# Another order of the score units and of TensorE's step in a fused attention loop

### What is the reference?

```python
# x: (2, 1024, 512), 32 heads of 16, float32
q, k = rotary(x @ wq.T), rotary(x @ wk.T)
scores = einsum('bqhd,bkhd->bhqk', q, k) * 16 ** -0.5
scores = where(causal, scores, -1e30)
x = layernorm(x + (softmax(scores) @ (x @ wv.T)) @ wo.T)
nx = x * rsqrt(mean(x * x) + 1e-5) * ln_w
x = layernorm(x + (silu(nx @ gate.T) * (nx @ up.T)) @ down.T)   # inner width 1792
```

### What was edited?

MAX_UNITS is listed in a new order, in which long and short units alternate more; ORDER, TensorE's sequence for a step, is another one, with the same counts of "m", "s" and "p"; and VectorE transposes the maxima before its fourth unit and not before its fifth.

```diff
-MAX_UNITS = [(qb, c, min(BLK, (qb + 1) * P - c * BLK)) for qb in reversed(range(QB))
-             for c in reversed(range(qb // 4 + 1))]
-TURN_AT = 4
+MAX_ORDER = ((4, 0), (2, 0), (4, 1), (1, 0), (5, 0), (5, 1), (6, 1), (7, 1), (3, 0), (6, 0), (7, 0), (0, 0))
+MAX_UNITS = [(qb, c, min(BLK, (qb + 1) * P - c * BLK)) for qb, c in MAX_ORDER]
+TURN_AT = 3
...
-ORDER, PV_LATE = "smmspmsmpsmmspmsmmspsmmspm", 2
+ORDER, PV_LATE = "mmspmsmmspmsmpsmmspsmmspms", 2
+assert sorted(MAX_ORDER) == [(qb, c) for qb in range(QB) for c in range(qb // 4 + 1)]
```

### What does the profiler show before the change?

One profiled execution on the slowest core, in us unless ns is written; L12 is line 12 of the kernel. 1 busy time (PEld: TensorE's weight loads), 2 busy tenths in 40 slices (PEclk: granted clock), 3 DMA queues, 4 the chain that ended last, 5 costly groups with the idle time before them and its releaser, 6 DMA issues.

```text
span 1156.0 us, 22835 instructions
## 1 busy us (share of the span) xinstructions
PE 1087.2 (94%) x8224; PEld 766.8 (66%) x8224; DVE 791.1 (68%) x1873; ACT 515.6 (45%) x919; POOL 110.8 (10%) x211
## 2 busy tenths in 40 slices
PE   7999869999999999999989899999999999999996
PEld 5788634555555555555445688887888788888885
DVE  5555578898888888888982655647564665646444
ACT  4122106777777777777765432332313231233220
POOL 1235410000000000000000100100010000000001
PEclk9999967999999999999989899999999999999999
DMA  6786644434443433334656210012001020000000
GB/s 240 233 254 219 190 143 120 108 78 81 80 86 79 84 77 76 75 76 80 170 154 196 61 67 1 1 56 77 14 1 55 1 91 1 1 1 37 0 0 36
DMA packets 60310, 98.20 MB, mean 85 GB/s; under 512 B 9536, under 2 KB 26432, under 8 KB 60224
## 3 DMA queue, kind: packets, MB, share of 16 engines
q1 hardware_dynamic: 60224, 97.02, 31.3%
HBM read 58.46 MB, written 38.01 MB: 83 GB/s over the span
## 4 chain that ended last, share of the span: by engine, by line
PE 84%; DVE 6%; ACT 4%; DMA 2%; SPq 2%; issue 1%; POOL 1%; ACTq 0%; POOLq 0%; DVEq 0%
PE psum L1120 51%; PE psum L1219 13%; PE psum L1187 10%; PE psum L1173 7%; ACT probs L732 3%; PE psum L1196 2%; DVE psum L905 1%; DMA qk_parts<-rot_lo 1%; SPq L398 1%; DVE row_max L901 1%; PE psum L1310 1%; DMA sum_recip<-recip 1%; DVE res L1014 0%; DMA x_raw<-xT 0%; DVE x_lo L833 0%
## 5 line engine op out<-in xcount | busy, mean ns | idle before, releaser
L732 ACT ACTIVATE probs<-psum 128x512 f32<-128x512 f32 x576 | 312.6, 595 | 135.3 <-PE psum L1196 88.7
L905 DVE CUSTOM_DVE_ANT_0 psum<-psum,later 128x512 f32<-128x512 f32 (+3 forms) x512 | 240.5, 517 | 54.4 <-PE psum L1173 50.6
L1187 PE MATMUL psum<-q_st,k_st 50*128 50x512 f32 (+3 forms) x768 | 157.8, 429 | 27.6 <-ACT probs L732 25.8
L1219 PE MATMUL psum<-probs,v_pair 128*32 128x256 f32 (+1 forms) x2816 | 174.0, 351 | 0.0
L1173 PE MATMUL psum<-k_st,q_st 48*128 48x512 f32 (+3 forms) x768 | 153.4, 427 | 11.2 <-DVE row_max L905 5.9
L901 DVE TENSOR_REDUCE row_max<-psum 128x2 f32<-128x1024 f32 x128 | 156.4, 1222 | 6.0 <-PE psum L1173 1.9
L997 DVE TENSOR_TENSOR hid<-psum,hid 128x512 f32<-128x512 f32 x56 | 38.7, 691 | 152.0 <-PE psum L1120 152.0
L1187 PEld LDWEIGHTS psum<-q_st,k_st 50*128 50x128 f32 x768 | 73.6, 188 | 84.8 <-ACT probs L732 74.7
L783 ACT ACTIVATE hid<-psum 128x512 f32<-128x512 f32 x56 | 33.5, 598 | 206.9 <-PE psum L1120 189.1
L1173 PEld LDWEIGHTS psum<-k_st,q_st 48*128 48x128 f32 x768 | 73.6, 192 | 74.7 <-DVE row_max L905 41.0
L1219 PEld LDWEIGHTS psum<-probs,v_pair 128*32 128x32 f32 x2816 | 79.7, 110 | 50.6 <-ACT probs L732 14.5
(11 more groups left out here) (109 smaller groups left out, 1568.0 us busy)
## 6 DMA issues: line engine op xcount, KB each, us to landing
qk_parts<-rot_hi SPq DMA_DIRECT2D x32, 512.0 KB, 5.2
q_st<-qk_parts SPq DMA_DIRECT2D x64, 192.0 KB, 4.4
k_st<-qk_parts SPq DMA_DIRECT2D x64, 192.0 KB, 4.8
qk_parts<-rot_lo SPq DMA_DIRECT2D x16, 512.0 KB, 5.7
attn_raw<-o_sb SPq DMA_DIRECT2D x64, 128.0 KB, 2.5
q_st<-m_turn SPq DMA_DIRECT2D x256, 2.0 KB
recip<-sum_recip SPq DMA_DIRECT2D x16, 256.0 KB
attn<-attn_raw SPq DMA_DIRECT2D x16, 256.0 KB
```

What stands on the lines that cost most here:

```text
L732: nc.scalar.activation(probs[:, n, :], st_ps[n % ST_RING], ACT.Exp, scale=SCALE)\
L905: ins = nc.vector.tensor_tensor_reduce(scores[:, h, 0:w], scores[:, h, 0:w], later[:, BLK - w:], 1.0, 2 * MASKED, ALU.add, ALU.max, own[:, ...
L1187: mm = nc.tensor.matmul(to[h], k_st[s][rows, kb * P:(kb + 1) * P], q_st[s][rows, q0 * P:(q0 + blocks) * P], start=True, stop=not cut)
L1219: mm = nc.tensor.matmul(o_ps[rows:rows + 2 * HD, cols:cols + count * P].rearrange("r (q x) -> r q x", x=P), v_pair[j % 2][:, kb, h, :], we ...
```

### What were the times without the change?

| what | value |
|---|---|
| median of 3 runs | 1158.69 us (1156.91 to 1159.81) |
| the profiled execution | 1157.76 us, span 1156.0 us |
| TensorE (PE) busy | 1087.2 us, 94% |
| VectorE (DVE) busy | 791.1 us, 68% |
| ScalarE (ACT) busy | 515.6 us, 45% |
| GpSimd (POOL) busy | 110.8 us, 10% |

### Did it help?

Change in run time: -1.1%.

| what | before | after |
|---|---|---|
| median, us | 1157.91 (1156.91 to 1159.81, 4 runs) | 1143.97 (1142.02 to 1151.08, 4 runs) |
| ratio | | 0.9889, 95% interval 0.9842 to 0.9936 |
| span of the profiled execution, us | 1156.0 | 1140.3 |
| a step of the loop, us | 14.00 | 13.57 |

The kernel became 13.9 us faster. In the profile after, L1175 are the "m" matmuls, L1189 and L1198 the "s" matmuls and masks, L1221 the "p" matmuls, L903 and L907 the reductions, L734 the exponentials, L891 the join.

The account below looks back on a forecast made before the run. VectorE and TensorE were taken to bound the loop step together, with 12.5 and 13.2 us of its 14.00 us busy; 30 steps x 0.5 us = 15 us off 1158.7 us gave 1143 us, range 1133 to 1156.

Parts of the forecast that it names:

- The term for a step: Attention loop, one step of two heads: 0.5 us off its 14.00 us as likeliest, over about 30 steps.
- a unit hides the making of the next one by its own length: VectorE's maxima: scores wait for the unit two before; reducing 1,024 columns takes 1.22 us, a 128-column unit's two 0.32 each.
- a VectorE that idles less: Attention loop: with short units between long ones, VectorE idles about 0.9 us a step instead of 1.5.
- Evenly spaced exponentials: Exponentials in the loop: spaced more evenly, so fewer scores stand close behind the last ones; no size of its own.
- nearly without a stall: TensorE in a loop step: following the new order, almost no stall, where 0.8 us of a step was idle before.
- Turning the maxima sooner only adds slack: VectorE's turn of the maxima: no time gained, as the step needing them starts after the copies in either order.
- The way to the other side: TensorE meets a value group over 1 us as VectorE runs dry: step 0.3 us longer, 1168 us; slower given 0.08.

### Why the time was right, and one reason behind it was not

**The time.** 1143 us was forecast, with 1133 to 1156 us as the range; 1143.97 us was measured, ratio 0.9889 (0.9842 to 0.9936). The sum was 30 steps of 0.5 us off 1158.7 us, which makes 1143.7. Measured are 0.40 us in a steady step (13.97 to 13.57 us), 11.75 us over the loop's 31 distances from one step to the next, and 3.9 us ahead of and behind them, which no term of the sum held. The term for a step was a quarter too large, and the uncounted ends made up for it. That the forecast came within 1 us is luck. That the steps in the middle become shorter, and by tenths of a microsecond each, held; the reason given for it did not.

**The main cause.** The step is shorter because TensorE loses less time to the ring of three PSUM banks, which hold the transposed scores until ScalarE has taken their exponentials. The next pair of transposed scores may be started only when the scores before have reached ScalarE (0.56 to 0.78 us after their start), one exponential has been taken (0.54 us) and TensorE has heard of it (0.11 us). Five of the nine distances between such starts equal this chain in either kernel, but not the same five. Before, they sum to 6.77 us, after to 6.37 us, while the other four take 7.23 and 7.20 us. TensorE itself, with no matmul running, stood 0.79 us a step for exponentials before and not at all after. With VectorE's work cut to less than half in both kernels (reductions over 64 or 128 columns), the steps stay at 13.97 and 13.57 us, so the 0.40 us are not VectorE's. With the exponentials halved, the steps fall to 13.28 and 13.02 us, so the exponentials cost both of them.

How the new order does it is in part a reading. It puts value groups behind the scores that come late, such as the unit of two parts, and short stretches behind those that come soon. Counted from the weight loads and not from the matmuls, though, the five distances fall by 0.20 us only, and the other four by 0.22, so what share each of the two has is not shown. And with halved exponentials 0.26 us of difference is left, of which no run tells how much is still the ring (weight loads waited 25.2 and 18.9 us for it in 300 us) and how much TensorE's own time.

**The step that failed: "a unit hides the making of the next one by its own length", and so the gain is a VectorE that idles less.** VectorE's idle time did fall, from (300 - 268.88) x 13.97 / 300 = 1.45 us a step to 1.15 us, where 0.9 us had been forecast. But it was a companion and not the cause: with its reductions cut to under half VectorE waited 171.1 us in 300 us of the kernel before, and the steady step was no longer and no shorter. VectorE's load tells only in the kernels that have one part of the change: 14.15 us a step with the new order of the maxima's units alone and 14.12 us with TensorE's new sequence alone, against 13.79 and 13.75 us with the cut reductions. There TensorE stands 0.61 or 0.67 us a step for a long reduction. With the two parts together it stands 0.30 us for one, just ahead of scores whose weights wait 0.16 us longer for an exponential, so that the step does not feel it.

**Evenly spaced exponentials.** The prediction named second, as a help, that fewer scores stand close behind the last ones. The ring is the main thing, but not in this way: the nine distances are no more even (1.28 to 1.95 us before, 1.21 to 1.98 after), and five lie at the ring's chain in either kernel. What changed is which units these are and what stands between them. TensorE "nearly without a stall" went a little too far: its idle time fell from 0.84 to 0.31 us a step by its busy time in 300 us (282.01 and 293.13 us), and halving the exponentials takes another 0.55 us off the step.

**Turning the maxima sooner only adds slack.** So it was in the steady step: 13.57 us with the turn in either place. The times with it put back (1147.57 us) and with it (1143.97 us) have ratios whose intervals overlap, and of the 6.4 us between their spans 2.95 lie in two early steps where the granted clock was 0.59 against 0.82. Whether the turn has a part in that clock is open.

**The way to the other side.** Feared was a step longer by 0.3 us, when TensorE meets a value group just as VectorE runs dry. That happens once a step after the change (VectorE idles 0.68 us behind a value group) and costs nothing, as VectorE does not set the step.

The Trainium skill, Perfetto Trace Analysis, section "Identifying Performance Opportunities", says that a gap that repeats for a stretch on the engine that should be saturated can mean too few buffers for the next tile. The trace agrees: the kernel before repeats 0.34 and 0.46 us ahead of the same two pairs of transposed scores in each step, 43 such waits in 300 us.

### What carries over to other kernels?

When an engine that runs in order feeds two consumers through small rings, measure the chain of each ring (write, use, word back) and compare it with the work that stands between two uses of that ring; only stretches shorter than the chain cost time, and each unit has a chain of its own. Long work behind the units whose chain is long looks like the better order, though no run here moved that alone. Try the order of both streams together: here the halves alone lost 8 and 10 us, a part of it in early steps at a lower clock, and both gained 14. Idle time that moves together with the gain proves nothing; cutting that engine's work in both kernels does.

The Trainium skill, PSUM — Partial Sum Buffer, section "Specifications (TRN2)", gives 8 banks per partition. The kernel's own allocation spends four on the maxima, three on the ring and one on the outputs, which makes 8. No run here tried a fourth bank for the ring.

### What did the hardware show unexpectedly?

The chain is not the same for every unit, and it hangs on where it is measured from. From the start of the matmul of transposed scores to its exponential it took 0.78 us for the unit of two 256-column parts and 0.63 us for the fifth unit of a step. For one and the same fourth unit it took 0.72 us before and 0.60 us after, but from the start of its weight load 0.72 and 0.71 us. Before, it stands behind a value group, and its matmul and weight load start together; after, it stands behind scores for the maxima, and its matmul starts 0.11 us later.

The steps repeat to a few hundredths of a microsecond (13.94 to 14.00 us before, 13.56 to 13.59 us after), so that one profile tells steps 0.04 us apart, while whole runs of one kernel differ by several microseconds (1142.02 to 1151.08 us). The granted clock goes with it: 0.98 over the run of 1142.02 us and 0.971 over the one of 1151.08. It is low early in the loop: TensorE runs at a granted clock of 0.50, the lower of its two levels (1.2 of 2.4 GHz), while it makes maxima alone and is busy 5.8 of 10 us (160 to 170 us in the changed kernel), and the mean from 180 to 200 us was 0.82 in the changed kernel's profile and 0.59 with the turn put back. What decides between the two was not tried, and where the 2.0 us behind the last step come from is open too.
